# One background step of ScalarE moved ahead of the decay in each 1024-token scan

## The edit

In ScalarE's program, in every round u of a 1024-token chunk, the first step of `BESIDE[u]` is issued before the decay of scan u+1; if the round has a second step, it stays behind the decay. The other engines' programs, the waits and the work itself are the same.

```diff
         made = 0
         for u in range(NU + 8):
             j, n = divmod(u, NS)
+            long = u < NU and LENGTH[u // GU] == SS
+            first = BESIDE[u][:1] if long else []
+            for p, i in first:
+                bg(p, i)
             while made < NU and made <= u + ahead(made, u):
                 decay(made)
                 made += 1
...
             if u < NU:
-                for p, i in BESIDE[u]:
+                for p, i in BESIDE[u][len(first):]:
                     bg(p, i)
```

## The computation

```python
h = layernorm(x) * (1 + ca) + sa                     # adaLN; then a second layernorm inside
u, res = split(layernorm(h) @ W_in + b_in)           # 1024 -> 2 * 2048
u = silu(conv4(u) + conv_b)
dt, B, C = split(u @ W_x); delta = softplus(dt @ W_dt + b_dt)
for t in range(4096):                                # 2048 channels, 16 states each
    s = exp(delta[t] * A) * s + (delta[t] * u[t]) * B[t]
    y[t] = sum_n(s * C[t])
y = (y + u * D) * silu(res)
x = x + ga * (y @ W_out + b_out + h)
h = layernorm(x) * (1 + cb) + sb
x = x + gb * (quantized_ffn(h))                      # 1024 -> 4096 -> 1024, values rounded to 8 bits
```

## The kernel as it stood

| what | value |
|---|---|
| time, three runs | 4068.28, 4227.51, 4223.32 us; median 4223.32 |
| profiled execution | 4066.85 us, span 4065.3 us (core 3) |
| spans of the 8 cores | 4023.5 to 4065.3 us, granted TensorE clock 0.813 to 0.817 |
| busy: VectorE / TensorE / GpSimd / ScalarE | 86% / 69% / 65% / 64% |
| chain that ended last | issue 28%, PE 27%, DVE 21%, ACT 12%, DMA 7% |

### One profiled run, no edit

The page is one execution under the profiler, slowest core; times in us unless marked ns, Lnnn a source line. Parts: engine busy times, 40 slices in busy tenths (PEclk is TensorE's granted clock), DMA queues, the critical chain, the costliest instruction groups (busy, mean ns, idle before and its releaser), DMA issues.

```text
span 4065.3 us, 54115 instructions; the slowest of 8 cores (4023.5 to 4065.3 us)
## 1 busy us (share of the span) xinstructions
PE 2788.6 (69%) x11536; PEld 1071.3 (26%) x11536; DVE 3511.7 (86%) x3357; ACT 2597.4 (64%) x3451; POOL 2661.2 (65%) x2399
## 2 busy tenths in 40 slices
PE   6357658366375357466598786957579687796969
PEld 2112213022031113022233232413124233342424
DVE  4469889789999899899999999999999999999920
ACT  3577877667768566767574756665766484766733
POOL 1357666566767776667687887876778787666610
PEclk9677778588596579588799898979789898897989
DMA  9754465644355745623445353633435446354545
GB/s 169 143 148 141 146 163 171 174 147 146 128 172 155 154 134 155 190 94 110 150 130 192 99 169 127 224 107 109 137 117 158 154 126 199 111 155 140 158 140 159
DMA packets 252574, 599.68 MB, mean 148 GB/s; under 512 B 23360, under 2 KB 126368, under 8 KB 244064
## 3 DMA queue, kind: packets, MB, share of 16 engines
q1 hardware_dynamic: 239248, 566.13, 44.5%
q0 software_dynamic: 13008, 30.09, 5.0%
HBM read 498.03 MB, written 140.77 MB: 157 GB/s over the span
## 4 chain that ended last, share of the span: by engine, by line
issue 28%; PE 27%; DVE 21%; ACT 12%; DMA 7%; SPq 2%; POOL 2%; DVEq 1%; ACTq 0%; POOLq 0%
DVE b_h L1294 12%; PE ps_w L1524 10%; DVE r_bt L1261 5%; ACT ps_dA L960 5%; PE ps_w L1498 3%; PE ps_w L1538 3%; PE ps_y L1567 3%; PE ps_w L1453 2%; DMA r_w<-wout_bf 2%; PE ps_w L1447 2%; POOL r_tmp L1649 2%; DMA b_u<-xs 1%; ACT b_u L862 1%; ACT r_yg L977 1%; DMA g_hbm<-b_u 1%
## 5 line engine op out<-in xcount | busy, mean ns | idle before, releaser
L1649 POOL TENSOR_TENSOR r_tmp<-b_h,b_C 128x1024 bf16<-128x1024 f32 (+1 forms) x1280 | 2224.0, 1738 | 917.9 <-DVE r_bt L1261 844.9
L1294 DVE TENSOR_TENSOR_SCAN b_h<-ps_dA,st_h,r_bt 128x1024 f32<-128x1024 f32 (+1 forms) x1280 | 2453.6, 1917 | 87.8 <-ACT ps_dA L960 67.0
L960 ACT ACTIVATE ps_dA<-r_g,c_pack 128x1024 f32<-128x1024 bf16 (+1 forms) x1280 | 1206.3, 944 | 673.8 <-DVE b_h L1294 673.2
L1567 PE MATMUL ps_y<-r_tmp,c_eye 128*128 128x512 bf16 x2048 | 787.2, 455 | 753.8 <-POOL r_tmp L1649 602.9
L1261 DVE TENSOR_TENSOR r_bt<-r_g,b_B 128x1024 bf16<-128x1024 bf16 (+1 forms) x1280 | 758.8, 593 | 7.0 <-DMA b_B<-bc_hbm 6.7
L1645 POOL COPY st_h<-b_h 128x1 f32<-128x1 f32 x1024 | 391.6, 382 | 215.3 <-DVE b_h L1294 90.6
L1567 PEld LDWEIGHTS ps_y<-r_tmp,c_eye 128*128 128x128 bf16 x2048 | 183.3, 102 | 1204.5 <-issue 1095.1
L1524 PE MATMUL ps_w<-b_t,r_w 128*128 128x512 bf16 x2048 | 485.7, 387 | 19.8 <-ACT b_t L905 17.6
L1538 PE MATMUL ps_w<-b_u,r_w 128*128 128x512 bf16 x2048 | 472.7, 380 | 0.2
L1524 PEld LDWEIGHTS ps_w<-b_t,r_w 128*128 128x128 bf16 x2048 | 203.2, 100 | 274.5 <-issue 44.3
L1447 PE MATMUL ps_w<-b_u,r_w 128*128 128x512 bf16 x896 | 227.9, 400 | 58.9 <-DVE b_s L1162 55.9
(11 more groups left out here) (177 smaller groups left out, 2586.0 us busy)
## 6 DMA issues: line engine op xcount, KB each, us to landing
r_w<-win_bf SPq DMA_DIRECT2D x112, 640.0 KB, 4.8
r_w<-w1q_bf SPq DMA_DIRECT2D x128, 512.0 KB, 3.7
r_w<-w2q_bf SPq DMA_DIRECT2D x128, 512.0 KB, 4.0
r_g<-g_hbm SPq DMA_DIRECT2D x48, 1024.0 KB, 6.0
g_hbm<-b_u SPq DMA_DIRECT2D x128, 256.0 KB, 2.8
r_w<-wout_bf SPq DMA_DIRECT2D x64, 512.0 KB, 4.2
b_u<-xs SPq DMA_DIRECT2D x32, 512.0 KB, 9.0
g_hbm<-b_u SPq DMA_DIRECT2D x32, 512.0 KB, 4.2
```

The costliest lines, as they stand in the source:

```text
L960: act.activation(decay_tile(u), r_g[j % 2][:, 0:LENGTH[c]], AF.Exp, scale=c_A[:, g * NS + n:g * NS + n + 1]).then_inc(s_dA, 1)
L1294: dve.tensor_tensor_scan(r_h[u % 3][:, 0:t], decay_tile(u), r_bt[u % 3][:, 0:t], st_h[:, col:col + 1], op0=OP.mult, op1=OP.add).then_inc(s ...
L1567: mm = pe.matmul(ps_y[:, hh * 512:(hh + 1) * 512], c_eye[:], r_tmp[v % 4][:, hh * 512:(hh + 1) * 512], start=(n == 0), stop=False)
L1649: pool.tensor_tensor(r_tmp[v % 4][:, 0:t], r_h[v % 3][:, 0:t], b_C16[:, o:o + t], OP.mult).then_inc(s_tmp, 1)
```

## On the chip

Slower: a run takes 4.5% more time than it did.

| what | before | after |
|---|---|---|
| median of the timed runs beside each other | 4145.8 us (4 runs, 4059.25 to 4227.51) | 4253.87 us (4 runs, 4252.3 to 4331.12) |
| ratio after / before | | 1.0454, 95% interval 1.0411 to 1.0496 |
| spans of the cores | 4023.5 to 4065.3 us | 4219.2 to 4250.8 us |
| granted TensorE clock, mean of a core | 0.813 to 0.817 | 0.800 to 0.802 |
| busy DVE / PE / POOL / ACT | 3511.7 / 2788.6 / 2661.2 / 2597.4 us | 3516.1 / 2867.8 / 2665.8 / 2590.7 us |

The kernel is slower by 4.5%, 185 us by the profiled spans (4250.8 - 4065.3).

The account below looks back on a forecast made before the run. The prediction took VectorE to bound the long chunks. About 20 us less waiting for background results, against about 10 us more for late decays, took about 10 us off 4067 us: 4057 us, range 4015 to 4235 us.

Parts of the forecast that it names:

- VectorE limits the long chunks: Long chunks: VectorE is the limit, busy 661 of 700 us in the stretch shown, ScalarE 451.
- What could be won: VectorE's waiting for ScalarE's background results, 47.7 us: a third to a half of it saved, about 20 us.
- The room of 2.6 us for the decay: From end of scan u-1 to latest decay start: injection, scan, injection less decay, 0.688 + 2.347 + 0.688 - 1.116 us.
- Most first steps find their data ready: ScalarE's moved steps in long chunks: most wait for no matmul, so 0.6 to 1.1 us each fits the 2.6 us.
- The growth of late decays by 10 us: VectorE's waits for decays that come late, 59.7 us before, were expected to grow by about 10 us.
- The way to the other side: Decay held behind first step's matmul wait: some 130 late by 0.9 us, about 115 us slower, 4180 us; over 2% slower 0.12.

## Afterwards

### Why the prediction was wrong

The main cause of the outcome: in the stretches where ScalarE's background is to evict what TensorE has just computed, the decay now waits, in ScalarE's program order, for a group of matmuls that it doesn't need, and the scan, the work of the limiting engine, waits for the decay. The scan's wait for the decay grew from 67.0 to 249.8 us, by 183 us, and the kernel by 185 us (ratio 1.0454, interval 1.0411 to 1.0496). The largest such stretches are the input-projection pairs, where TensorE computes two groups of 8 matmuls and a convolution for each channel group and ScalarE reads their results out of the matmul banks. A kernel that moved the step in the rounds of these pairs alone took 2.96% more than before, and one that moved nothing there but put the mere wait for the matmul ahead of the decay took 2.20% more.

- **VectorE limits the long chunks: right.** It was busy 3511.7 us before and 3516.1 us after, and the 183 us that its scans waited longer for decays are nearly the 185 us that the kernel lost.
- **What could be won, about 20 us less waiting of VectorE for background results of ScalarE: too large, and outweighed.** Two waits were counted on, one in the input-projection pairs (for L841) and one in the steps behind them (for L862). Over the whole execution they went from 37.9 + 26.6 to 47.3 + 14.4 us, so the second fell by 12 us and the first rose by 9. With the step moved in all rounds but those of the pairs and the first FFN layer the second fell to 14.4 us too, but the wait for the decay rose from 67.0 to 92.2 us, and the kernel took 0.28% more, not less.
- **The room of 2.6 us for the decay: this step failed, in how it was counted.** The prediction counted from the end of scan u-1, which releases the decay, as if ScalarE stood ready there. It took ScalarE's 460 us of waiting for scans (600 to 3300 us) as idle time just where the moved step goes. But that is a sum over some rounds: 281 of the 733 decays of this length waited, and in the others the decay came directly behind other work of ScalarE. In the rounds of the input-projection pairs only 14 of 182 decays had waited for a scan, and the decay started 1.8 us (median) after the end of the scan that released it; after the change, 4.4 us. In one loop of the pairs before the change the decay ended 0.07 us before VectorE was through with the injection, behind a step that had itself waited 3.61 us for its matmul: there the room was spent.
- **Most first steps find their data ready, since their matmuls belong to the round before: this step failed, and it carried the forecast.** The matmuls do belong to the round before in the table, but TensorE reaches a step and then waits. It starts the matmuls when VectorE has emptied one of two banks, and that is VectorE's background of nearly the same time. In one such loop after the change VectorE emptied the bank, TensorE took 3.2 and 1.9 us for two groups of matmuls, and ScalarE evicted both before it came to the decay, so the next scan started 6.25 us after the one before it; at the corresponding place before the change it was 3.18 us. In the stretches of the pairs, putting only the wait ahead of the decay cost 98 us, moving the step 119 us, and putting 0.6 us of work without a wait there 27 to 42 us.
- **The growth of late decays by 10 us: mis-sized as a consequence.** It was 183 us. The time from scan to scan in the long chunks grew by 186 us: 122 us in the pairs, 42 us in the first FFN layer, where every second step is an eviction with a second pass of 1.06 us behind it, and 22 us elsewhere. That the FFN part has the same cause is argued from its rows, not shown by a run of its own: in its last stretch the scan's wait for the decay went from 4.1 to 16.2 us, and ScalarE's wait for the matmuls of that layer from 6.6 to 20.2 us.
- **The way to the other side: named with its mechanism, too small and too unlikely.** It said that the first step waits for its matmul with the decay behind it, at 4180 us. That is what happened. It took 130 late decays at 0.9 us each; there were 149 waits in place of 60, at 249.8 / 149 = 1.7 us each in place of 1.1. A loss of over 2% had a chance of 0.12.
- **Not forecast: TensorE's clock.** With longer waits TensorE was granted 0.87 to 0.88 instead of 0.93 to 0.98 in the pairs, and the decay now hangs on its matmuls. With the step moved in the pairs alone and that idle time filled with matmuls that add nothing, the clock returned to 0.94 to 0.97. The pairs' loss fell from 119 to 91 us, after 8.6 us for the filling itself are taken off, which is what it cost in the kernel before. So about three quarters of the loss there are the order and one quarter the clock, by one trace of each kernel.

The Trainium skill, in PSUM — Partial Sum Buffer, section Engine vs sequencer instructions, calls the queues of ScalarE, VectorE and GpSimd "strict FIFO". The trace agrees: where only a wait was put ahead of the decay, the decay waited 24.7 + 22.9 us for matmuls in one stretch of 154 us, though it reads none of their results. The queue's order itself was no surprise; what was missed is whose event the head of the queue would be waiting for.

### What to carry to other kernels

When an instruction that feeds the limiting engine shares an in-order queue with background work, ask for each step that is to go ahead of it which event that step will be waiting for then, and follow the event back to the engine that produces it; a place in the same table of turns says nothing of when it comes. Count the room of the critical instruction from where its engine really is in a timeline of each kind of stretch, and read the count beside a sum of idle time: 460 us of idle before 281 of 733 decays leaves 452 without any. If steps are to be moved at all, leave out those that wait for the engine that trails, and expect little: here the steps outside the pairs and the first FFN layer made the kernel 0.3% slower.

### What the runs showed of the hardware

A group of 8 matmuls of the pairs mostly took 1.9 us (L1447, L1451 after). In the kernel after one took 3.2 us when TensorE had waited 3.12 us for its bank. The windows show the granted clock over that group and over the next one:

```profile
2955.20:2958.50 3.30, 3.27 (x10) 1.25 (x10) 3.30 (x4) 0.00 (x0) 2.07 (x1) 0.58 0.13 46
2958.50:2960.50 2.00, 2.00 (x11) 0.93 (x10) 0.63 (x2) 0.84 (x2) 1.77 (x3) 1.00 0.00 0
```

The first stood at 0.58 on average, most of it at the lower level of 1.2 GHz with starts 0.43 us apart, the second at 2.4 GHz throughout. At the corresponding place of the kernel before, after a wait of 2.16 us, the group ran at 1.00. Over the whole execution 13 of the 112 such groups took more than 2.5 us before and 32 after, and the mean matmul of them rose from 400 to 438 ns. So an order in ScalarE's queue that made TensorE wait longer also made the matmuls longer that ScalarE then waited for. The Trainium skill, in TensorE: Matmul & The Clock Gate, section HAM oscillation — how this bites in real kernels, describes this pattern, in which short bursts of matmuls between waits start at the lower clock again each time. The first row above agrees for its group, though here the wait is for a bank and most groups (80 of 112) stayed below 2.5 us; filling the waits brought the stretches of pairs back to 0.94 to 0.97.
